# Input normalised on ScalarE, weights loaded with the 13th block, row loads respaced

### Which function is being tuned?

```python
h = relu(layernorm(x));  x = x + relu(adj @ (h @ W0) + b0)
h = relu(layernorm(x));  h1 = relu(adj @ (h @ W1) + b1)
x = x + relu(adj @ (h1 @ W2) + b2)
h = relu(layernorm(x));  t1 = adj @ h;  t2 = 2 * (adj @ t1) - h
x = x + (h @ K0 + t1 @ K1 + t2 @ K2 + b3)
h = relu(layernorm(x));  x = x + (adj @ h) / adj.sum(-1) @ W3
```

### Which lines change?

Four things change. The normalisation of the input (not that of later products) goes from one VectorE pass, `(x - mean) * rstd`, to one ScalarE pass, `relu(x * rstd + shift)`, with `shift = -mean * rstd` made by a small VectorE operation. The weights and biases, 448 KB and 256 KB, were requested by ScalarE's queue as the first thing and are now requested by SyncE's queue behind the load of the 13th block. The loads of row parts are planned from step 36 on, one every 2.45 steps, where it was from step 92 on, one every 2.0 steps. And the model's constants and due times change (input tiles are due shortly before use, `t`'s two buffers are modelled), so all the planned orders can shift.

```diff
     START: [("stats", "DVE", 880, None), *NORM[1:3], ("scale", "DVE", 320, "deviation"),
+            ("normalize", "ACT", 1540, "scale"), *NORM[4:]],
...
-QUARTER, LOAD, ..., DEGREE_LOAD, LATENCY = 681, 3050, 1920, 2290, 590, 1260, 1525, 150
+QUARTER, LOAD, ..., DEGREE_LOAD, LATENCY = 681, 2900, 1920, 2290, 590, 1260, 1900, 150
-DEGREE_FIRST, DEGREE_EVERY = 92, 2.0
+DEGREE_FIRST, DEGREE_EVERY = 36, 2.45
-        return 4 * QUARTER * i * 1.06
+        return 10000 + 4 * QUARTER * i * 1.05
+    work(("small", 0, 0), "DMA", 2000, {("load", 12, 0)}, 0)
+    work(("combine", 0, 0), "DVE", 510, {("small", 0, 0)}, 80000)
-            work(("x", r, 0), "DMA", 800, {...}, 4000 * n - 20000)
+            work(("x", r, 0), "DMA", 800, {...}, step_due(first_use[0, r]) - 24000 if n else 0)
-            goal = step_due(first_use[p + 1, r])
+            goal = step_due(first_use[p + 1, r]) - (8000 if p == START else 0)
+            if step in ("bias", "add_kept") and len(t_users) > 1 and t_users[-2] not in t_read:
+                continue
...
+            def load_small(_, __):
+                sp.dma_start(w[:], weights).then_inc(small_loaded, 16)
+                sp.dma_start(b[:], biases).then_inc(small_loaded, 16)
...
-            act.dma_start(w[:], weights).then_inc(small_loaded, 16)
-            act.dma_start(b[:], biases).then_inc(small_loaded, 16)
...
+            def normalize(p, r):                                     # ScalarE, input only
+                k = parity(p, r)
+                act.wait_ge(scaled, PLACE["DVE"]["scale", p, r])
+                for s in range(KT):
+                    step = nc.scalar.activation(subs(u[:, k, :])[:, s, :], subs(columns(x, r))[:, s, :], ACT.Relu,
+                                                bias=shift[:, k, s:s + 1], scale=rstd[:, k, s:s + 1])
+                step.then_inc(x_normalized, 1)
...
+            def scale(p, r):                                         # VectorE
+                k = parity(p, r)
+                dve.wait_ge(std_ready, PLACE["ACT"]["deviation", p, r])
+                nc.vector.reciprocal(rstd[:, k, :], std[:, k, :]).then_inc(rstd_ready, 1)
+                dve.wait_ge(rstd_ready, PLACE["DVE"]["scale", p, r])
+                nc.vector.scalar_tensor_tensor(shift[:, k, :], moments[:, k, :, 0], -1.0, rstd[:, k, :],
+                                               ALU.mult, ALU.mult).then_inc(scaled, 1)
...
-            for n, (_, step, p, r) in enumerate(ORDER["DVE"]):
-                if n == 24:
-                    combine_weights()
+            for _, step, p, r in ORDER["DVE"]:
```

More of the change, by code:

```diff
@@ L111 @@
 PARTIAL = {(p, r) for p, r, kind in GROUPS if kind == "n"}
-NORM = [("stats", "DVE", 1120, "residual"), ("aggregate", "DVE", 630, "stats"), ("deviation", "ACT", 290, "aggregate"),
-        ("normalize", "DVE", 1550, "deviation"), ("high", "ACT", 620, "normalize"), ("low", "DVE", 690, "high")]
+NORM = [("stats", "DVE", 880, "residual"), ("aggregate", "DVE", 400, "stats"), ("deviation", "ACT", 290, "aggregate"),
+        ("normalize", "DVE", 1300, "deviation"), ("high", "ACT", 620, "normalize"), ("low", "DVE", 690, "high")]
 FRONT = [("evacuate", "ANY", 690, None), ("post", "PE", 900, "evacuate")]
@@ L120 @@
 FOLLOW = {
-    START: [("stats", "DVE", 1120, None), *NORM[1:]],
+    START: [("stats", "DVE", 880, None), *NORM[1:3], ("scale", "DVE", 320, "deviation"),
+            ("normalize", "ACT", 1540, "scale"), *NORM[4:]],
     0: FRONT + BIAS + NORM,
@@ L126 @@
         ("low", "DVE", 690, "high"), ("post", "PE", 900, "transpose"), ("add", "DVE", 690, "post")],
-    4: FRONT + [("add", "DVE", 690, "post"), ("stats", "DVE", 1120, "add"), *NORM[1:]],
+    4: FRONT + [("add", "DVE", 690, "post"), ("stats", "DVE", 880, "add"), *NORM[1:]],
     5: FRONT + [("divide", "DVE", 1380, "post")],
 }
-QUARTER, LOAD, HIGH, LOW, SAVE, DEGREE, DEGREE_LOAD, LATENCY = 681, 3050, 1920, 2290, 590, 1260, 1525, 150
+QUARTER, LOAD, HIGH, LOW, SAVE, DEGREE, DEGREE_LOAD, LATENCY = 681, 2900, 1920, 2290, 590, 1260, 1900, 150
 SHARED = {"z": {"post", "post_kept"}, "turned": {"transpose"}}
 RELEASE = {"z": {"bias", "add", "divide", "add_kept"}, "turned": {"keep", "low"}}
-DEGREE_FIRST, DEGREE_EVERY = 92, 2.0
+DEGREE_FIRST, DEGREE_EVERY = 36, 2.45
 def engine_orders():
@@ L179, in engine_orders @@
         if p == START:
-            work(("x", r, 0), "DMA", 800, {("x", ENDED[n - 1][1], 0) if n else None}, 4000 * n - 20000)
+            work(("x", r, 0), "DMA", 800, {("x", ENDED[n - 1][1], 0) if n else None}, step_due(first_use[0, r]) - 24000 if n else 0)
         names = [f[0] for f in FOLLOW[p]]
         if p < 5 and (p + 1, r) in first_use:
-            goal = step_due(first_use[p + 1, r])
+            goal = step_due(first_use[p + 1, r]) - (8000 if p == START else 0)
         else:
@@ L226, in engine_orders @@
     held = {"z": None, "turned": None}
+    t_users, t_read = [], set()
     orders = {e: [] for e in free}
@@ L234, in engine_orders @@
                 continue
-            start = max(free[e], when + (0 if step in ("tile", "load", "x", "degree_load") else LATENCY))
+            if step in ("bias", "add_kept") and len(t_users) > 1 and t_users[-2] not in t_read:
+                continue
+            start = max(free[e], when + (0 if step in ("tile", "load", "x", "small", "degree_load") else LATENCY))
             rank = (start, -1 if e == "PE" and step != "tile" else due[key])
@@ L247, in engine_orders @@
                 held[what] = None
+        if step in ("bias", "add_kept"):
+            t_users.append(key)
+        if step in ("residual", "add_kept") or step == "low" and key[1] == 1:
+            t_read.add((step if step == "add_kept" else "bias", *key[1:]))
         if step == "tile":
@@ L301, in build @@
         rstd = sbuf("rstd", [P, 2, KT])
+        shift = sbuf("shift", [P, 2, KT])
         degrees = sbuf("degrees", [P, TILES, DEGREE_PARTS])
@@ L334, in build @@
         rstd_ready = semaphore("rstd_ready")
+        scaled = semaphore("scaled")
+        x_normalized = semaphore("x_normalized")
         normalized = semaphore("normalized")
@@ L442, in load_rows @@
                                  row_loaded[d % DEGREE_SLOTS], 16)
-            steps = dict(load=load, x=load_x, degree_load=load_rows)
+            def load_small(_, __):
+                sp.dma_start(w[:], weights).then_inc(small_loaded, 16)
+                sp.dma_start(b[:], biases).then_inc(small_loaded, 16)
+            steps = dict(load=load, x=load_x, small=load_small, degree_load=load_rows)
             for _, step, p, r in ORDER["DMA"]:
@@ L509, in high @@
                 else:
-                    act.wait_ge(normalized, PLACE["DVE"]["normalize", p, r])
+                    if p == START:
+                        act.wait_ge(x_normalized, PLACE["ACT"]["normalize", p, r])
+                    else:
+                        act.wait_ge(normalized, PLACE["DVE"]["normalize", p, r])
                     step = nc.scalar.activation(out, u[:, parity(p, r), :], ACT.Relu)
@@ L520, in _ @@
             steps = dict(split_high=split_high, degree=degree, evacuate=evacuate, save=save,
-                         deviation=deviation, high=high, keep=keep)
+                         deviation=deviation, normalize=normalize, high=high, keep=keep)
             for _, step, p, r in ORDER["ACT"]:
@@ L527, in _, with combine @@
             nc.vector.memset(eps[:], EPS).then_inc(constants_made, 1)
-            def combine_weights():
+            def combine(_, __):
                 dve.wait_ge(small_loaded, 32)
@@ L591, in normalize @@
                     dve.wait_ge(transposed, PLACE["PE"]["transpose", *last])
-                dve.wait_ge(rstd_ready, PLACE["DVE"]["normalize", p, r])
+                dve.wait_ge(rstd_ready, BLOCKS + PLACE["DVE"]["normalize", p, r])
                 for s in range(KT):
@@ L635, in divide @@
                 step.then_inc(out_ready, 1)
-            steps = dict(split_low=split_low, evacuate=evacuate, bias=bias, residual=residual, add=add,
-                         stats=stats_of, aggregate=aggregate, normalize=normalize, low=low,
+            steps = dict(split_low=split_low, combine=combine, evacuate=evacuate, bias=bias, residual=residual, add=add,
+                         stats=stats_of, aggregate=aggregate, scale=scale, normalize=normalize, low=low,
                          add_kept=add_kept, divide=divide)
-            for n, (_, step, p, r) in enumerate(ORDER["DVE"]):
-                if n == 24:
-                    combine_weights()
+            for _, step, p, r in ORDER["DVE"]:
                 steps[step](p, r)
```

### Where does the old version spend its time?

How to read it: one execution, slowest core, us unless ns; L and a number is a source line. 1 busy time by engine, 2 the same in 40 slices (tenths; PEclk the granted TensorE clock), 3 DMA queues, 4 the chain that set the end, 5 groups by cost and what they waited for, 6 DMA issues and landing times.

```text
span 1134.7 us, 12638 instructions
## 1 busy us (share of the span) xinstructions
PE 1109.1 (98%) x5120; PEld 921.1 (81%) x5120; DVE 732.6 (65%) x847; ACT 665.2 (59%) x638; POOL 0.7 (0%) x6
## 2 busy tenths in 40 slices
PE   4999999999999999999999999999999999999998
PEld 3777888888888888888888888888878888888886
DVE  7999775655665544777666475544547666549985
ACT  5775544443766575676676566666665344437663
POOL 0000000000000000000000000000000000000000
PEclk9999999999999999999999999999999999999999
DMA  9999565654998899878989887889986656548896
GB/s 373 367 369 351 215 226 199 224 219 152 357 392 309 305 333 330 329 265 308 337 315 334 293 331 290 313 319 322 330 296 239 244 193 215 202 170 326 323 358 216
DMA packets 56217, 328.70 MB, mean 290 GB/s; under 512 B 6240, under 2 KB 6240, under 8 KB 24928
## 3 DMA queue, kind: packets, MB, share of 16 engines
q1 hardware_dynamic: 55872, 327.18, 78.6%
q10 hardware_dynamic: 288, 0.72, 0.2%
HBM read 325.78 MB, written 2.10 MB: 289 GB/s over the span
## 4 chain that ended last, share of the span: by engine, by line
PE 84%; DVE 7%; DMA 5%; ACT 2%; issue 1%; SPq 0%; DVEq 0%; ACTq 0%
PE acc L705 26%; PE acc L709 26%; PE acc L706 26%; DVE a_low L537 5%; PE z L672 4%; DMA adj_row<-adj_rows 3%; DMA raw<-adj_blocks 2%; ACT a_high L472 1%; DVE u L594 1%; PE turned L663 1%; PE z L680 1%; ACT adj_row L479 0%; DVE g_low L606 0%; DVE stats L577 0%; ACT y L486 0%
## 5 line engine op out<-in xcount | busy, mean ns | idle before, releaser
L537 DVE TENSOR_TENSOR a_low<-raw,a_high 128x2048 fp32r<-128x2048 f32 x244 | 556.7, 2288 | 294.5 <-ACT a_high L472 294.3
L472 ACT ACTIVATE a_high<-raw 128x2048 fp32r<-128x2048 f32 x244 | 467.1, 1915 | 317.7 <-PE acc L709 273.2
L705 PE MATMUL acc<-a_high,g_high 128*128 128x512 f32 x1536 | 605.2, 394 | 17.6 <-DVE g_low L606 17.6
L709 PE MATMUL acc<-a_low,g_high 128*128 128x512 f32 x1536 | 599.3, 390 | 0.6 <-DVE a_low L537 0.6
L706 PE MATMUL acc<-a_high,g_low 128*128 128x512 f32 x1536 | 598.6, 390 | 0.0
L705 PEld LDWEIGHTS acc<-a_high,g_high 128*128 128x128 f32 x1536 | 289.0, 188 | 75.8 <-DVE g_low L606 18.6
L709 PEld LDWEIGHTS acc<-a_low,g_high 128*128 128x128 f32 x1536 | 288.7, 188 | 63.6 <-DVE a_low L537 3.2
L706 PEld LDWEIGHTS acc<-a_high,g_low 128*128 128x128 f32 x1536 | 289.1, 188 | 57.7
L479 ACT ACTIVATE adj_row<-adj_row 128x1024 f32<-128x1024 f32 x128 | 134.6, 1052 | 59.1 <-DMA adj_row<-adj_rows 58.2
L672 PEld LDWEIGHTS z<-w,y 128*128 128x128 f32 x384 | 49.8, 191 | 6.9 <-ACT y L486 3.2
L672 PE MATMUL z<-w,y 128*128 128x128 f32 x384 | 51.0, 276 | 1.5 <-ACT y L486 1.4
(11 more groups left out here) (30 smaller groups left out, 111.7 us busy)
## 6 DMA issues: line engine op xcount, KB each, us to landing
raw<-adj_blocks SPq DMA_DIRECT2D x244, 1024.0 KB, 6.5
adj_row<-adj_rows SPq DMA_DIRECT2D x128, 512.0 KB, 5.7
x<-x_t SPq DMA_DIRECT2D x8, 256.0 KB, 7.9
out_t<-x SPq DMA_DIRECT2D x8, 256.0 KB, 6.7
w<-weights ACTq DMA_DIRECT2D x1, 448.0 KB, 4.5
b<-biases ACTq DMA_DIRECT2D x1, 256.0 KB, 5.8
```

Source lines behind the costliest of these rows:

```text
L472: nc.scalar.activation(a_high[:, l % SPLIT_SLOTS, :], raw[:, l % RAW_SLOTS, :], ACT.Copy).then_inc(high_split, 1)
L537: nc.vector.tensor_tensor(a_low[:, l % SPLIT_SLOTS, :], raw[:, l % RAW_SLOTS, :], a_high[:, l % SPLIT_SLOTS, :].bitcast(F32), ALU.subtract ...
L705: nc.tensor.matmul(out, g_high[p % 2][:, g_at], high, start=first and k == 0, stop=False)
L709: step = nc.tensor.matmul(out, g_high[p % 2][:, g_at], low, start=False, stop=last and k == KT - 1)
```

### How fast was the old version?

| what | before |
|---|---|
| median of 3 runs (range) | 1140.28 us (1139.57 to 1142.16) |
| profiled execution: own time / span | 1136.48 us / 1134.7 us |
| PE busy | 1109.1 us, 98% |
| DVE busy | 732.6 us, 65% |
| ACT busy | 665.2 us, 59% |
| DMA read, mean rate | 325.78 MB, 289 GB/s |
| `split_low` (L537, DVE), 244 of them | 2288 ns each |
| `split_high` (L472, ACT), 244 of them | 1915 ns each |
| row sum (L479, ACT), 128 of them | 1052 ns + 186 ns each |
| granted TensorE clock | full, in every slice |

### What was predicted before the run?

TensorE was taken to bound the kernel, busy 98% of the span. Terms of 3 us (sweep), 1.3 us (row loads) and 0.3 us (smaller stalls) summed to 4.6 us, so 1140.3 became 1135.7 us, with 8 chances in 10 for 1131.0 to 1140.5 us.

### Faster or slower?

The edit saved 0.75% of the run time.

| what | before | after |
|---|---|---|
| median of timed runs (range) | 1141.53 us (1139.57 to 1146.1, 6 runs) | 1133.19 us (1132.17 to 1136.42, 6 runs) |
| ratio after / before | | 0.9925, 95% interval 0.9906 to 0.9945 |
| profiled execution: own time / span | 1136.48 / 1134.7 us | 1132.17 / 1130.4 us |
| first matmul starts | 15.01 us | 14.57 us |
| first matmul of step 31 starts | 108.93 us | 107.57 us |

The kernel is 8.3 us faster by the medians, but the two profiled executions differ by 4.3 us only: that of the kernel before was one of its best.

What follows compares the result with a forecast made beforehand.

Steps and rivals of the forecast that it cites:

- TensorE is 98% busy, only where it lacks work can anything be gained: Whole kernel: TensorE bounds it, busy 98% of the span, so only places where it lacks work can give anything.
- 0.96 MB less ahead of the first block, so TensorE starts 2 us sooner: Kernel start: about 0.96 MB fewer ahead, 2.3 us at 414 GB/s, less a few tenths for ScalarE's longer pass.
- In the sweep only DMA idle time comes back, since VectorE and the DMA engines are both full, and 12 tiles instead of 16 in 11 us show it: First sweep, to about 109 us: besides the start, only DMA idle time returns, 14% of 11 us, 1.5 us.
- The predicted 3 us for the sweep: First sweep, up to about 109 us: earlier start and recovered DMA idle time together counted as 3 us gained.
- The wider spacing of the row loads gives 1.3 us near 835 us, and 0.3 us elsewhere: Near 820 to 840 us: spacing 2.45 instead of 2.0 steps lowers DMA load, 1.3 us; smaller stalls elsewhere, 0.3 us.
- ScalarE's longer pass may hold high parts, 6 us in all: First sweep: half of eight longer passes cost TensorE 1.5 us each, giving about 1144 us; slower by over 0.2%: 0.11.

### Why was the prediction right on the time and wrong on the cause?

**The main cause.** The kernel got faster because the planning model books the load of a row part at 1900 ns instead of 1525 ns, and with the lists that come of it ScalarE waits less for these loads. The kernel before with that number alone changed took 1133.22 us against 1140.08 us (ratio 0.9929, interval 0.9903 to 0.9956), as fast as the kernel after (1133.19 us, ratio 0.9925). The kernel after with that number put back took 1143.18 us (ratio 1.0016). That the wait for row loads is what costs was shown by a third run: the kernel before with a third buffer for row parts, all lists unchanged, took 1133.59 us against 1142.52 us (ratio 0.9923, interval 0.9898 to 0.9947). A row load takes 5.7 us (median) from request to landing, up to 8.7 us; with two buffers the next can be asked for only when the sum two back is done; ScalarE's list is strictly in order, so high parts and evacuations stand behind the waiting sum, and TensorE in the end behind them. ScalarE waited for row loads 58 to 80 us in the traces of the kernels at 1141 to 1143 us, and 33 to 53 us in the traces of those at 1133 to 1136 us; one kernel at 1140.58 us, with evacuations moved ahead, lies between at 56.1 us. The total alone does not give the time of an execution: the one with 58.2 us took 1136.5 us and the one with 56.1 us took 1141.2 us.

How the number shortens the wait is not separated. With 1900 the kernel before asks for row loads in twos 22 times and not 31 times, and its 128 row loads are requested over 656 us and not 569 us. In every kernel with 1900 they take 620 to 656 us, and in every kernel with 1525 565 to 576 us. The run with a third buffer had the dense loads (565 us) and was fast, so density costs nothing where a third buffer stands ready; with two buffers either the pairs or the density may be what makes the wait.

**"TensorE is 98% busy, only where it lacks work can anything be gained": right.** PE's busy time went from 1109.1 to 1108.2 us. The gain is stalls alone, and waits of TensorE for the copied product fell from 3.5 to 0.7 us between the two traces.

**"0.96 MB less ahead of the first block, so TensorE starts 2 us sooner": wrong.** The block took 8.00 us where it took 7.98 us, and TensorE began 0.44 us sooner, no more than the 0.47 us by which the block was requested sooner. In the first 10 us the DMA engines moved 270 GB/s at a share of 0.75, about 2.7 MB, where the block and the two input tiles ahead of it are 1.6 MB: the two block loads requested within 1 us behind it shared the engines with it. The sum counted only the bytes ahead of the block. The Trainium skill (DMA: Bandwidth & Descriptors, Queues, rings and completion order) says that completion is not first in, first out per issuing engine; this trace does not show that, since the first three blocks landed in the order of their requests, at 9.65, 12.10 and 14.59 us. The start also varies: two other executions with these opening lists had TensorE start at 14.41 and 12.40 us, so one trace in three shows the forecast 2 us or more.

**"In the sweep only DMA idle time comes back, since VectorE and the DMA engines are both full, and 12 tiles instead of 16 in 11 us show it": wrong in its reading.** The missing tiles were a stall of TensorE of 2.1 us at 84 us, and it waited there for an input tile's low part, whose high part stood in ScalarE's list behind a block's high part. All five traces with the opening lists of the kernel before have this stall, with 2.0 to 2.6 us between two starts of matmuls. The two with the new planning numbers and the old front (the normalisation on VectorE, the weights requested first) do not have it, so there the order of the lists removed it, and the shorter VectorE list was not needed for that. The pass itself matters too: with the input's normalisation alone put back on VectorE the kernel took 1135.56 us and not 1133.19 us, though the bytes were the same. Whether VectorE's list or the transfers set the rest of the sweep is open, since traces of the same opening lists differ by over 2 us at step 24. An execution that began 2.2 us sooner kept 2.1 us of it to the end, but its block loads were requested that much sooner as well. The predicted 3 us for the sweep were 1.4 us in the pair of traces; putting back normalisation, weights and input order together cost 2.6 us by the medians (1135.80 against 1133.19 us, in two sessions whose kernels before agree within 0.3 us), and about 5 us by the ratios (0.9971 against 0.9925).

**"The wider spacing of the row loads gives 1.3 us near 835 us, and 0.3 us elsewhere": wrong in size, and in what makes the loads sparser.** The place was right, a row load in front of TensorE's work, and the trace has 2.2 us there. But with start and spacing of the row loads put back, the kernel lost nothing (1132.75 us, ratio 0.9933). These two numbers hardly set the density: with them put back the row loads still took 620 us, and with 2.45 kept but the load's cost put back they took 576 us, as in the kernel before (569 us). The loads did become sparser, through the planning cost, which the prediction did not name. That a lower load on the DMA engines is not needed for the gain is shown by the third buffer, with the same loads over 565 us. And the row loads' stalls were worth about 7 us by the medians, not 1.6 us. The step that failed is that they were sized from one trace of one execution of 1136.5 us, while the kernel's median was 1140.3 us already then: the missing 4 us are stalls that this execution had few of. A second profiled execution, of 1143.0 us, had stalls of 4.7 us in all near 564, 650 and 803 us, where the first had 0.4 us, and a lower clock.

**The planning numbers in the diff were not costed at all.** They have no term in the sum, and one of them carried the result.

**"ScalarE's longer pass may hold high parts, 6 us in all": did not happen.** TensorE's waits for `a_low` in the sweep came to 2.6 us against 0.6 us, but with the pass back on VectorE they were 4.5 us, so the longer pass is not what made them.

The forecast gain was 4.6 us and the measured one is 8.3 us. The predicted 1135.7 us lies only 2.5 us from the measured 1133.19 us because the sum started from 1140.3 us, 1.2 us under the later median of 1141.53 us, and because the term for the sweep was rather too large while that for the row loads was about 5 us too small. That the time came near is in good part luck. How the gain divides between the front and the planning cost is open: the kernel before with the planning cost alone is as fast as the whole change (1133.22 and 1133.19 us), although the whole change is 2 us ahead of it at step 48 in the traces (155.62 us against 157.68 us), and taking the front out of the whole change costs 2.6 us by the medians. The intervals are 4 to 6 us wide. The new start and spacing alone, in the kernel before, was not tried, nor was the new list of ScalarE without the new list of transfers.

### What carries over to other kernels?

Where engines take fixed lists in order, read the waits of every engine that feeds TensorE, not only TensorE's: a wait of ScalarE for a side stream with too few buffers is paid later, at a place that moves from run to run. Moving the operation that was late did not help here (1140.58 us) while the stream behind it still waited; another buffer (1133.59 us), or a plan that books more time for the load (1133.22 us), did. The Trainium skill (Perfetto Trace Analysis, Optimization Strategy) says that a gap that repeats on the engine that should be saturated can mean too few buffers; here the repeated gaps were on ScalarE, which feeds that engine, and the run with a third buffer took 1133.59 us against 1142.52 us. When a plan has a number for the spacing of a stream, look in the trace whether the stream keeps to it: here the cost of a load set the spacing, and the number named after it hardly did. And compare the profiled execution's own time with the median before sizing anything from a trace.

### What did the runs show of the hardware?

TensorE's clock fell after a stall of barely over 2 us in one execution and not in another. The windows of the kernel before in its first profile, then in its second (stretch, length, PE, PEld, clock, DMA share, GB/s):

```profile
84.00:88.00 4.00, 2.46 (x6) 1.12 (x6) 1.00 0.84 283
```

```profile
84.00:88.00 4.00, 2.04 (x4) 1.14 (x4) 0.57 0.82 287
```

Just before, TensorE had started no matmul for 2.5 us in the first and 2.6 us in the second. The granted clock of 0.57 in the second stretch is mostly the lower level, 1.2 GHz: matmuls started 427 ns apart instead of 228 ns until 87.7 us, 1.6 us lost on top of the stall. In the 35 executions of the kernel before in one session, the 9 with a mean clock of 1.000 took 1139.5 us on average and the 6 with 0.996 took 1143.7 us; part of that is the stalls themselves. The kernel after had 0.999 or 1.000 in each. So a stall can cost TensorE more than its length. The Trainium skill (TensorE: Matmul & The Clock Gate, What's actually happening) gives the two levels and says that idleness returns the engine to the lower one; the second trace agrees, with its 0.57.

The first block's landing varied with the same lists: it landed at 9.65, 9.50 and 7.33 us, and TensorE began at 14.57, 14.41 and 12.40 us, in three executions of kernels that open alike.
